# Image lift from four row groups in pairs, lifts and third-convolution pieces between the taps of the first, and the amplitude scaling on GpSimd

## The edit

The 32 lifts are issued in 16 pairs. The image lies on 128 partitions, 32 for each pair of images (6 with data, the rest zero), the weights in four copies, so that the two lifts of a pair use adjacent row groups of the array and two banks. Pairs of lifts, and the third convolution of an earlier pass cut in four pieces, are issued between the taps of the first convolution, and in the last pass between the taps of the second. The first convolution runs one pass ahead of the second, with four buffers for its GELU. The image comes in four transfers of 128 partitions. ScalarE releases the layers before the sigmoids; VectorE copies the embeddings and GpSimd multiplies them by the amplitude. The spectral weights' first transfers wait for the first of the two sigmoids.

```diff
...
@@ -191,10 +191,10 @@
 
         toki = ab1[:, 0:1024].bitcast(I32)
         oh = [ab1[:, 1024 + 520 * i:1024 + 520 * (i + 1)] for i in range(2)]
-        g1 = [ab1[:, 2064 + 516 * i:2064 + 516 * (i + 1)] for i in range(2)]
+        g1 = [ab1[:, i:i + 516] for i in (2064, 2580, 5700, 6216)]
         g2 = [ab1[:, 3096 + 516 * i:3096 + 516 * (i + 1)] for i in range(2)]
         embt = sp1[:, 8192:8192 + TT * 68].rearrange("p (t e) -> p t e", e=68)
-        xin = [sp1[0:6, PX * i:PX * (i + 1)] for i in range(2)]
+        xin = sp1[:, 0:PX]
 
 
         eb3, rb3 = (x[:, :, :].rearrange("p a n -> p (a n)").rearrange("p (t d) -> p t d", d=D) for x in (eb, rb))
...
@@ -297,23 +297,22 @@
                 sp.dma_start(toki[:, 512 * (b % 2):512 * (b % 2 + 1)], toks[b:b + 1, :].to_broadcast([P, S])
                              ).then_inc(toks_in[b % 2], 16)
 
-            def image(bp):
-
-                if bp >= 2:
-                    sp.wait_ge(fc0_mm, 8 * (bp - 1))
-                sp.dma_start(xin[bp % 2], xs[bp]).then_inc(x_in[bp % 2], 16)
-
-            ids(0)
-            ids(1)
+            def image(i):
+
+                sp.dma_start(xin[:, 1024 * i:1024 * (i + 1)], xs[:, 1024 * i:1024 * (i + 1)]).then_inc(x_in[i], 16)
+
+            for b in range(4):
+                ids(b)
             image(0)
+            ids(4)
             image(1)
-            for b in range(2, 6):
-                ids(b)
+            ids(5)
             image(2)
             ids(6)
+            image(3)
             ids(7)
-            image(3)
             sp.dma_start(cst[:, :], cmain).then_inc(const_in, 16)
+            sp.wait_ge(tact, 2)
 
             with sp.Fori(0, LAYERS) as l:
                 def weights(n):
...
@@ -361,17 +360,25 @@
         @block.gpsimd
         def _(pool):
 
+            nc.gpsimd.memset(oh[0], 0.0)
+            nc.gpsimd.memset(oh[1], 0.0).then_inc(pad0, 1)
+            for i in range(4):
+                nc.gpsimd.memset(g1[i], 0.0)
             for i in range(2):
-                nc.gpsimd.memset(oh[i], 0.0)
-                nc.gpsimd.memset(g1[i], 0.0)
-                nc.gpsimd.memset(g2[i], 0.0).then_inc(pad0, 1)
+                ins = nc.gpsimd.memset(g2[i], 0.0)
+            ins.then_inc(pad0, 1)
 
             nc.gpsimd.memset(ampr[:, 0, :], 0.0).then_inc(e_free, 1)
             nc.gpsimd.memset(ampr[:, 1, :], 0.0).then_inc(summed, 1)
             nc.gpsimd.memset(basis[:, :], 0.0).then_inc(field_mm, 1)
             nc.gpsimd.memset(fieldt[:, :], 0.0).then_inc(inverse_in, 1)
+            G = nc.gpsimd.tensor_tensor
             pool.wait_ge(tvec, 1)
-            G = nc.gpsimd.tensor_tensor
+            pool.wait_ge(tact, 3)
+            G(tv[:, 3], tv[:, 4], tv[:, 11], ALU.mult).then_inc(amp_ready, 1)
+            pool.wait_ge(amp_ready, 1)
+            G(amps[:, :, :], amps[:, :, :], bc(tv[:, 3], D), ALU.mult).then_inc(amp_ready, 1)
+            pool.wait_ge(amp_ready, 2)
             with pool.Fori(0, LAYERS) as l:
                 def unit_sum(m):
 
...
@@ -426,7 +433,7 @@
 
             V = nc.vector
             dve.wait_ge(text_in, 16)
-            dve.wait_ge(pad0, 2)
+            dve.wait_ge(pad0, 1)
 
             def one_hots(b):
                 i = b % 2
...
@@ -477,7 +484,7 @@
             dve.wait_ge(emb_out, B)
 
             lp = [embt[:, :, 64 + k] for k in range(4)]
-            cen, ph, absw, amp, cxs = tv[:, 0], tv[:, 1], tv[:, 2], tv[:, 3], tv[:, 4]
+            cen, ph, absw = tv[:, 0], tv[:, 1], tv[:, 2]
             rw = [tv[:, 5 + s] for s in range(SCALES)]
             sw2 = tv[:, 10, 0:SCALES]
             link(V.tensor_scalar(tv[:, 9], lp[0], 0.05, None, ALU.mult))
...
@@ -490,10 +497,9 @@
                 link(V.tensor_scalar(rw[s], absw, c("widths", lo=s, n=1), EPS, ALU.mult, ALU.add))
                 link(V.reciprocal(rw[s], rw[s]))
             link(V.tensor_tensor(sw2, c("swts"), c("swts"), ALU.mult))
-            dve.wait_ge(tact, 3)
-            link(V.tensor_tensor(amp, cxs, tv[:, 11], ALU.mult))
-            link(V.tensor_tensor(amps[:, :, :], embt[:, :, 0:D], bc(amp, D), ALU.mult))
-            V.tensor_copy(tv[:, 9], amp).then_inc(tvec, 1)
+            V.tensor_copy(tv[:, 11], lp[2])
+            V.tensor_copy(amps[:, :, :], embt[:, :, 0:D]).then_inc(tvec, 1)
+            dve.wait_ge(tvec, 1)
 
             CHAINED = 32
 
...
@@ -811,34 +817,38 @@
 
             def lift(n):
 
-                xg, bp = n % 8, n // 8
+                xg, bp = n // 4, n % 4
                 act.wait_ge(fc0_mm, n + 1)
                 A(hbuf[:, bp, 512 * xg:512 * (xg + 1)], banks[4 + n % 2][:, :], ACT.Identity,
                   bias=c("fc0_b")).then_inc(fc0_act, 1)
 
+            def gelu1(b):
+
+                act.wait_ge(conv1_mm, b + 1)
+                if b >= 4:
+                    act.wait_ge(conv2_mm, b // 2 - 1)
+                A(g1[b % 4][:, 2:2 + S], banks[b % 2][:, :], ACT.Gelu, bias=c("cb1")).then_inc(conv1_act, 1)
+
+            gelu1(0)
+            gelu1(1)
             for q in range(BP):
                 for i in range(2):
-                    act.wait_ge(conv1_mm, 2 * q + i + 1)
-                    if q:
-                        act.wait_ge(conv2_mm, q)
-                    A(g1[i][:, 2:2 + S], banks[i][:, :], ACT.Gelu, bias=c("cb1")).then_inc(conv1_act, 1)
-                for n in range(8 * q, 8 * q + 4):
-                    lift(n)
+                    for n in range(8 * q + 4 * i, 8 * q + 4 * i + 4):
+                        lift(n)
+                    if q < BP - 1:
+                        gelu1(2 * q + 2 + i)
                 act.wait_ge(conv2_mm, q + 1)
                 if q >= 2:
                     act.wait_ge(ctx_mm, q - 1)
                 A(g2[q % 2][:, 1:1 + S], banks[2 + q % 2][:, :], ACT.Gelu, bias=c("cb2")).then_inc(conv2_act, 1)
-                for n in range(8 * q + 4, 8 * q + 8):
-                    lift(n)
-            act.wait_ge(ctx_mm, BP)
-            act.wait_ge(emb_out, B)
-            A(tv[:, 4].rearrange("p (q i s) -> p q i s", q=BP, i=2),
-              banks[7][:, 0:TT].rearrange("p (q s i) -> p q i s", q=BP, i=2), ACT.Sigmoid, bias=c("cb3")).then_inc(tact, 1)
-            A(tv[:, 11], embt[:, :, 66], ACT.Sigmoid).then_inc(tact, 1)
             act.wait_ge(fc0_act, 32)
             nc.scalar.copy(bn[:, 14:15], c("fc0_b")).then_inc(h_ready, 16)
             nc.scalar.copy(bn[:, 15:16], c("fc0_b")).then_inc(mix_mm, NW)
-
+            act.wait_ge(ctx_mm, BP)
+            A(tv[:, 4].rearrange("p (q i s) -> p q i s", q=BP, i=2),
+              banks[7][:, 0:TT].rearrange("p (q s i) -> p q i s", q=BP, i=2), ACT.Sigmoid, bias=c("cb3")).then_inc(tact, 1)
+            act.wait_ge(tvec, 1)
+            A(tv[:, 11], tv[:, 11], ACT.Sigmoid).then_inc(tact, 1)
             def basis_part(l, stage_name, step):
                 m, part = AT_STEP.get((stage_name, step), (0, ""))
                 if part == "s":
...
@@ -1029,54 +1039,74 @@
         def _(pe):
             mm, tr = nc.tensor.matmul, nc.tensor.transpose
             pe.wait_ge(text_in, 16)
-            def lift(n):
-                xg, bp = n % 8, n // 8
-                if xg == 0:
-                    pe.wait_ge(x_in[bp % 2], 16 * (bp // 2 + 1))
-                if n >= 2:
-                    pe.wait_ge(fc0_act, n - 1)
-                mm(banks[4 + n % 2][:, :], c("fc0", slice(0, 6)), xin[bp % 2][:, 512 * xg:512 * (xg + 1)],
-                   start=True, stop=True).then_inc(fc0_mm, 1)
-
-            for q in range(BP):
+            def lift(j):
+
+                xg = j // 2
+                pe.wait_ge(x_in[xg // 2], 16)
                 for i in range(2):
-                    b = 2 * q + i
-
-                    pe.wait_ge(onehot, b + 1)
-                    if q:
-                        pe.wait_ge(conv1_act, b - 1)
-                    for t in range(4):
-                        ins = mm(banks[i][:, :], c("cw1", lo=128 * t, n=128), oh[i][:, 2 * t:2 * t + S],
-                                 start=(t == 0), stop=(t == 3))
-                    ins.then_inc(conv1_mm, 1)
-
-                    if b >= 1:
-                        pe.wait_ge(emb_out, b)
-                    for st in range(ST):
-                        ins = mm(banks[6][:, 68 * st:68 * (st + 1)], oh[i][0:64, 3 + P * st:3 + P * (st + 1)],
-                                 c("emb", slice(0, 64)), start=True, stop=True)
-                    ins.then_inc(emb_mm, 1)
-                for n in range(8 * q, 8 * q + 4):
-                    lift(n)
+                    bp = 2 * (j % 2) + i
+                    rows = slice(32 * bp, 32 * bp + 32)
+                    if j:
+                        pe.wait_ge(fc0_act, 2 * j - 1 + i)
+                    mm(banks[4 + i][:, :], c("fc0", rows), xin[rows, 512 * xg:512 * (xg + 1)],
+                       start=True, stop=True).then_inc(fc0_mm, 1)
+
+            def conv1(b):
+
+                i = b % 2
+                pe.wait_ge(onehot, b + 1)
+                if b >= 2:
```

(65 more changed lines are left out.)

## The program it belongs to

```python
# image: x (8, 64, 64, 3), read as 16 images of 64 x 64
h = jnp.einsum('bhwi,ic->bhwc', x, fc0_w) + fc0_b          # the lift, 3 -> 64
for l in range(4):                                         # the layers
    sc = _spectral_conv(h, w1r[l] + 1j * w1i[l], w2r[l] + 1j * w2i[l])
    ...
# text: byte_sequence (8, 512), 64 symbols
amps = emb[byte_sequence]
h = gelu(_conv1d(onehot, w1, b1, 3))                       # 64 -> 128, 7 taps
h = gelu(_conv1d(h, w2, b2, 2))                            # 128 -> 64, 5 taps
ctx = sigmoid(_conv1d(h, w3, b3, 1))[:, 0, :]              # 64 -> 1, 3 taps
amps = amps * ctx[:, :, None]
lp = locality_shapes[byte_sequence]
amp_scale = sigmoid(lp[..., 2])
...
basis_total = basis_total + basis * (amp_scale[..., None] * scale_weights[s] ** 2)
semantic_field = jnp.einsum('bsp,bsd->bpd', basis_total, amps)
```

## The kernel as it stood

| | |
|---|---|
| median of 3 runs | 1275.21 us (1274.27 to 1275.42) |
| profiled execution: time, span | 1273.85 us, 1272.2 us |
| mean granted TensorE clock | 0.871 |
| TensorE matmul busy | 1082.5 us (85%) |
| TensorE weight load busy | 659.1 us (52%) |
| VectorE busy | 766.6 us (60%) |
| ScalarE busy | 665.2 us (52%) |
| GpSimd busy | 173.5 us (14%) |

### Its profile

The page is one execution under the profiler, slowest core; times in us unless marked ns, Lnnn a source line. Parts: engine busy times, 40 slices in busy tenths (PEclk is TensorE's granted clock), DMA queues, the critical chain, the costliest instruction groups (busy, mean ns, idle before and its releaser), DMA issues.

```text
span 1272.2 us, 27308 instructions
## 1 busy us (share of the span) xinstructions
PE 1082.5 (85%) x10542; PEld 659.1 (52%) x10542; DVE 766.6 (60%) x1162; ACT 665.2 (52%) x883; POOL 173.5 (14%) x164
## 2 busy tenths in 40 slices
PE   7999979888688978589989597988869996897896
PEld 3455668544458734349744266764423322375275
DVE  2001758658667847686858675775873542453567
ACT  2222256677865677774667775566787213001610
POOL 1000012212102211201212201221232000000022
PEclk9777888899799889698989888789979998765998
DMA  2000746740146860045851035561000000000001
GB/s 73 20 16 1 221 151 238 184 158 1 43 115 238 230 196 1 11 126 183 267 157 78 1 95 176 206 172 40 1 34 1 0 3 2 1 1 1 1 13 26
DMA packets 45097, 110.57 MB, mean 87 GB/s; under 512 B 9929, under 2 KB 9929, under 8 KB 44809
## 3 DMA queue, kind: packets, MB, share of 16 engines
q1 hardware_dynamic: 35296, 90.74, 22.1%
q10 hardware_dynamic: 9216, 16.78, 5.6%
q0 software_dynamic: 448, 1.19, 0.3%
HBM read 73.83 MB, written 1.18 MB: 59 GB/s over the span
## 4 chain that ended last, share of the span: by engine, by line
PE 54%; issue 21%; DVE 11%; ACT 5%; POOL 4%; DMA 4%; DVEq 1%; POOLq 0%; SPq 0%; ACTq 0%
PE bank L1161 8%; PE bank L1146 6%; PE bank L1113 4%; PE bank L1321 3%; PE bank L1049 3%; PE bank L1188 3%; PE bank L1123 3%; PE bank L1038 2%; PE bank L1445 2%; PE bank L1365 2%; DVE eb L536 2%; PE bank L1296 2%; PE bank L1067 2%; DMA abuf<-stage 2%; POOL eb L386 2%
## 5 line engine op out<-in xcount | busy, mean ns | idle before, releaser
L1230 PE MATMUL bank<-cst,abuf 128*128 128x256 f32 x512 | 133.0, 403 | 20.4 <-ACT hbuf L923 10.6
L1161 PEld LDWEIGHTS bank<-big 128*64 128x64 f32 x4096 | 134.2, 145 | 18.1 <-issue 18.1
L1161 PE MATMUL bank<-big 128*64 128x16 f32 x4096 | 137.6, 214 | 7.0 <-issue 6.8
L583 DVE BATCH_NORM_STATS2 stats<-hbuf 128x6 f32<-128x512 f32 x128 | 85.1, 688 | 89.5 <-ACT hbuf L923 86.4
L1230 PEld LDWEIGHTS bank<-cst,abuf 128*128 128x128 f32 x512 | 93.8, 195 | 85.4 <-issue 46.5
L524 DVE TENSOR_SCALAR rb<-xd,tv 128x512 f32<-128x512 f32 x128 | 107.7, 882 | 17.1 <-DVE xd L518 12.8
L851 ACT ACTIVATE eb<-xd,tv 128x512 f32<-128x512 f32 x128 | 85.3, 714 | 48.9 <-POOL basis L388 40.1
L382 POOL TENSOR_TENSOR basis<-eb 128x512 f32<-128x512 f32 x32 | 41.4, 1293 | 493.0 <-DVE eb L536 439.8
L1146 PE MATMUL bank<-cst,abuf 128*64 128x64 f32 x2048 | 83.2, 253 | 17.0 <-DMA abuf<-stage 15.1
L1146 PEld LDWEIGHTS bank<-cst,abuf 128*64 128x64 f32 x2048 | 79.7, 167 | 21.9 <-DMA abuf<-stage 18.8
L862 ACT ACTIVATE rb<-rb 128x1024 f32<-128x1024 f32 x64 | 67.6, 1057 | 42.4 <-DVE rb L529 31.3
(11 more groups left out here) (270 smaller groups left out, 1671.1 us busy)
## 6 DMA issues: line engine op xcount, KB each, us to landing
big<-wspec SPq DMA_DIRECT2D x128, 512.0 KB, 5.6
abuf<-stage SPq DMA_DIRECT2D x64, 256.0 KB, 3.4
abuf<-big ACTq DMA_DIRECT2D x64, 256.0 KB, 4.2
abuf<-toks SPq DMA_DIRECT2D x8, 256.0 KB, 3.6
abuf<-ctail SPq DMA_DIRECT2D x1, 1036.5 KB, 4.8
posb<-pos SPq DMA_DIRECT2D x4, 256.0 KB, 3.2
posb<-pos POOLq DMA_DIRECT2D x4, 256.0 KB, 7.6
out<-tok SPq DMA_DIRECT2D x8, 128.0 KB, 2.0
```

What stands on the lines that cost most here:

```text
L583: V.bn_stats(stats[:, q, :], hbuf[:, q % BP, 512 * (q // BP):512 * (q // BP + 1)]).then_inc(o_stats, 1)
L1161: ins = mm(banks[p % 2][64 * i:64 * i + 64, :].rearrange("p (b k r) -> p k b r", b=B, r=2)[:, kx], wring[:, n % NW, 512 * i + C * k:512 * ...
L1230: ins = mm(banks[OB[(2 * pair + hh) % NO]][:, 256 * h:256 * (h + 1)], abuf[:, 2 * xg + h, P * (2 * jj + hh):P * (2 * jj + hh + 1)], c("idf ...
```

## Measured

The edit saved 2.5% of the run time.

| | before | after |
|---|---|---|
| median | 1275.32 us (4 runs, 1274.27 to 1276.83) | 1243.36 us (4 runs, 1236.38 to 1246.10) |
| profiled execution: time, span | 1273.85, 1272.2 us | 1236.38, 1234.7 us |
| mean granted TensorE clock | 0.871 | 0.894 |
| TensorE matmul busy | 1082.5 us | 1037.0 us |

The ratio is 0.9747, 95% interval 0.9708 to 0.9787: faster, by 32 us in the medians. A ratio leaves out an execution that is more than 1.5% above the fastest of its kernel.

What follows compares the result with a forecast made beforehand. TensorE was taken as the limit from the first convolution to the layers, so time taken from it there leaves the total. The terms -17.7 - 14 + 3 - 2 = -31 gave 1245 us, range 1235 to 1261.

Steps and rivals of the forecast that it cites:

- new waits: Third one-hot behind short VectorE operations, wanted earlier, and last third convolution waiting for its GELU: plus 3 us.
- The lifts run side by side: Stage before the layers: a pair of lifts takes about 0.86 us, sixteen pairs 13.8 instead of 31.5, minus 17.7.
- Spread light work keeps the clock up: Convolutions before the layers: light work between taps should seldom lower the clock; 14 of 21 us counted as gain.
- The terms add: Whole kernel: lifts -17.7, clock -14, waits +3 and layers' start -2 sum to -31 us, giving 1245 us.
- The clock may stay at half through the whole stage: Taps, lifts, second convolutions: some 50 us of columns take twice as long, total near 1280 us; chance of slower 0.04.
- The transition: At the layers: VectorE's 2.29 us scaling moves to GpSimd, TensorE no longer waits for the sigmoids: minus 2 us.

## Afterwards

### Why the prediction was right

The forecast was 1245 us (1235 to 1261); 1243.36 was measured. The main cause of the gain is the stage before the layers, in which TensorE is the limit from 7 us on: in the profiled executions it ends 34.4 us earlier (129.9 to 95.5 us). About 21 us of that are the convolutions, whose matmuls are the same as before, and which ran in part at half clock in every pass and now run at full clock; 14.6 us are lifts that run two at a time. By the two traces the terms are:

| term | forecast | measured |
|---|---|---|
| lifts, 31.5 us before, 16 pairs of 1.06 after | -17.7 | -14.6 |
| clock: taps of the first convolution 39.0 to 33.1, second convolution 23.3 to 18.2, third 20.7 to 10.5 | -14 (of 21 counted) | -21.1 |
| new waits: 0.6 us for a one-hot, 1.0 us for the last GELU | +3 | +1.6 |
| VectorE's scaling moved, TensorE released before the sigmoids | -2 | 0 |
| sum | -31 | -34 |

The measured terms are from the fastest execution of the changed kernel; 0.3 us of the clock term are in the first taps, where the granted clock was 1.00 in both. That the sums agree within 3 us is in part luck: the clock term was 7 us too small, and against it the lifts were 3 too large and the release and scaling 2. The medians are 32 us apart, and no trace tells which term is smaller there.

- *The lifts run side by side.* Right in kind, 3 us too large: from four matmuls in four quadrants in 1.09 us I put a pair at 0.86, and it takes 1.06, almost what the four take. With both lifts of a pair in one row group, two took 1.91 us. (The Trainium skill's "TensorE: Matmul & The Clock Gate", section "Why this matters for your kernels", says that a matmul over 32 rows takes as long as one over 128 and that the gain lies in running several at once; the trace agrees: at full clock four lifts over 6 rows took 3.8 us one after another, and four taps over 128 rows 3.6.)
- *Spread light work keeps the clock up.* Right, and stronger than forecast: it was 1.00 in all of the stage (and up to 90 us in a second trace, of the kernel with the scaling put back), where I counted two thirds of the 21 us, and the last third convolution, which I had left at half speed, gained 2.4 us of them.
- *The terms add.* This step was wrong, though the total doesn't show it. The sum has 17.7 us for the pairs and 14 for the order as if each could be had alone. With the pairs in the old order the time was that of before (ratio 0.9996, 0.9966 to 1.0025): ScalarE, which takes 0.69 us for each bank, made each second pair wait 0.86 us, so that the lifts still took 29.1 us, and the clock fell to half in every pass, the second convolutions taking 6 to 7 us instead of 4.4. With the new order but no two lifts side by side it was that of before too (1.0016, 0.9974 to 1.0057): the lifts took 1.9 us a pair and the clock fell to half for over 20 us. Both together gave 0.9747. The order gives ScalarE time between pairs, the pairs keep the light work short, and of the orders tried only the two together held the clock.
- *The clock may stay at half through the whole stage* (my way to the other side, about 1280 us). It didn't in the changed kernel, but it was no empty fear. With the same spread order and the two lifts of a pair one after the other it stayed at half for over 20 us in a stretch. With the four pairs of a pass in one block the stage ended 36 us later (1272.12 us in all), with only the third convolution in one block 15 us later (1252.02 us). In both TensorE ran for stretches of 14 us and more at 0.50 in the last pass.
- *The transition.* Counted at 2 us, and worth nothing, for the reason that was named and not counted: VectorE's earlier start ended in a longer wait for the first layer's transfers. It was 4.13 us against 2.07 with the scaling back on VectorE, and both kernels were at the same matmul at 116.6 and 116.7 us. The kernel with the scaling put back took 1237.60 us, ratio 0.9780 (0.9712 to 0.9848).

Still open: what exactly makes the clock fall. The runs show that light work in blocks, or made longer, brings the fall; that the zero rows read with each lift aren't needed for most of it (with 6 rows instead of 32 the clock held up to 88 us of 99); and not whether they matter at the margin, where that kernel's times spread from 1244 to 1271 us. The 7.0 us between the profiled execution (1236.38) and the median of the changed kernel are open too. The mean granted clock of its other executions was 0.884 to 0.886 instead of 0.894, so they spent more time at half clock; whether in this stage or in the layers no trace shows.

### What to carry to other kernels

Where light matmuls (few rows or few columns) stand in blocks and TensorE is the limit, read the granted clock of each stretch, and count what the work behind the light block loses too: here 2.84 us of two-column matmuls at full clock were followed by a second convolution that took 1.8 us more, and in the last pass by 14 us at half clock. Put the light work in small pieces between dense matmuls and shorten it by row groups at the same time; here each of the two alone gained nothing, so an experiment with one of them would have dismissed the pair. Before an operation is moved off an engine at a stage's start, look for the next wait for a transfer that follows: it may already be what is paid.

### What the runs showed of the hardware

- The granted clock fell while TensorE was busy without a gap: 15.00 us busy in 15.00 at 0.50, in the kernel with the new order and single row groups. The Trainium skill's "TensorE: Matmul & The Clock Gate", section "Why this matters for your kernels", tells to avoid idle gaps between bursts of matmuls; here the clock fell without one, in stretches with light work.
- The level seems to depend on what went before, not on the present work alone. Second-convolution pairs alternating with pairs of lifts ran at 0.50 for 14 us when they began at half clock (third convolution in a block); the same alternation, with two-column pieces added to it, ran at 1.00 from 75 to 90 us in the changed kernel, which came to it at full clock. The two stretches aren't quite the same work, so this is a reading and not a test.
- Twelve two-column float32 matmuls with 128-column weights (24 instructions) took 2.84 us at full and 5.28 us at half clock. Their 24 weight loads took 2.75 us at 1.00 and 5.07 at 0.51, so the loads follow the granted clock too.
- GpSimd multiplied 128x2048 float32 values in 3.62 us, VectorE in 2.29 us, and VectorE's copies beside it were hardly slowed: four took 2.63 us, and 2.47 later with GpSimd idle.
